# A residual by accumulated transposes, bo centred on VectorE, and a step table from GpSimd

### What does this kernel compute?

```python
h = layernorm(x)                                   # no gain
q, k = elu(h@Wq+bq)+1, elu(h@Wk+bk)+1; v = h@Wv+bv # per head
k = k / sqrt(sum(k*k) + 1e-6)
y = h + (q @ (k^T v)) @ Wo + bo
x1 = x + normalise(y)*gamma + beta
g = layernorm(x1); s = g @ w_router                # per token
top = the 768 of 1024 tokens with the largest s, per batch
out = x1 + where(top, gelu(g @ w_block), g)
```

### What was edited?

- y = h + qM is now an `is_transpose` matmul of hT with the identity that starts the bank, and the product with M accumulated on it. `back`, its fold and its copy go.
- h loses its column of ones (`norm_sb` gets a 129th column for the key matrix). The copies of hT add a column `lift` = 1 + centred bo; the squares of y and `y_gamma` take the 1 off again. VectorE makes `lift` and the fold's matrix `off_lift` from a broadcast bo in `lift_by_bo`.
- Wk and Wq are folded, waited for and copied apart, Wk first; Wv comes later.
- The step table is written by nine memsets on GpSimd, once, in place of two tables of eight ScalarE products each; VectorE's `rise` is 2 or 0 to fit the one table.
- A call of its own loads gelu's table on ScalarE after the last exponentials.
- BUSY, the number of idle matmuls at the start, goes from 11 to 8. The PSUM plan and the order of calls in all queues are new (not shown).

```diff
 # GpSimd
-            def back_masks():
-                ...
+            def step_table():
+                link(nc.gpsimd.memset(rise_by[:], 1.0 / LANES))
+                for i, step in enumerate(STEPS):
+                    part, at = SLOTS[i]
+                    last = nc.gpsimd.memset(rise_by[at:at + LANES, part, :], step / 2)
+                last.then_inc(steps_set, 1)
+                pool.wait_ge(steps_set, 1)
...
             roots1(1)
-            back_masks()
+            value_masks()
+            step_table()
             roots1(2)
 # ScalarE
-                nc.scalar.copy(hT[:, u], bank_of(("h", u))).then_inc(hT_done, 1)
+                nc.scalar.activation(hT[:, u], bank_of(("h", u)), ACT.Identity, bias=lift[:, 0:1]).then_inc(hT_done, 1)
...
-            def step_tables(n):
-                ...
-                    last = nc.scalar.mul(rise_by[at:at + LANES, n, part, :], ones16[at:at + LANES, :],
-                                         step / 2 if RISE_KINDS[n] == "A" else step)
+            def gelu_table():
+                nc.scalar.preload_act_table_set("gelu_apprx_tanh_and_others")
 # VectorE
+            def lift_by_bo():
+                dve.wait_ge(centre_set, 1)
+                dve.wait_ge(bo_in, 16)
+                nc.vector.scalar_tensor_tensor(out=bo_terms[:], in0=bo_all[:], scalar=1.0, in1=centre[:], op0=ALU.mult,
+                                               op1=ALU.mult, accum_out=bo_c[:, 0:1]).then_inc(bo_centred, 1)
+                dve.wait_ge(bo_centred, 1)
+                nc.vector.scalar_tensor_tensor(out=off_lift[:], in0=bo_c[:, 0:1].to_broadcast([P, P]), scalar=-1.0 / D,
+                                               in1=centre[:], op0=ALU.mult, op1=ALU.add).then_inc(off_lift_set, 1)
+                nc.vector.tensor_scalar(lift[:], bo_c[:], 1.0, None, ALU.add).then_inc(lift_set, 1)
...
             first_stats(0)
+            lift_by_bo()
             first_stats(1)
 # TensorE
-            def fold_qk():
-                ...
+            def fold_k():
+                ...
+                nc.tensor.matmul(o, mean[:], bias_rows[:, P:2 * P], start=True, stop=False)
+                pe.wait_ge(wk_in, 16)
+                pe.wait_ge(off_lift_set, 1)
+                nc.tensor.matmul(o, off_lift[:], w_sb[:, P:2 * P], start=False, stop=True).then_inc(wk_full, 1)
...
                 for t in range(TH):
                     o = y[:, t * P:(t + 1) * P]
-                    nc.tensor.matmul(o, qT[:, u, t * P:(t + 1) * P], M_sb[:, b], start=True, stop=False)
-                    last = nc.tensor.matmul(o, hT[:, u, t * P:(t + 1) * P], back[:], start=False, stop=True)
+                    nc.tensor.matmul(o, hT[:, u, t * P:(t + 1) * P], ident[:], is_transpose=True, start=True, stop=False)
+                    last = nc.tensor.matmul(o, qT[:, u, t * P:(t + 1) * P], M_sb[:, b], start=False, stop=True)
```

More of the change, by code:

```diff
@@ L281, in sum3_set @@
         def sum3_set(u):
-            by = [v for v in late if SUM_BY[v] == SUM_BY[u]]
-            return sum3_dve if SUM_BY[u] == "D" else sum3_act, by.index(u) + 1 if SUM_BY[u] == "D" else 2 * by.index(u) + 2
+            n = [v for v in late if SUM_BY[v] == SUM_BY[u]].index(u) + 1
+            return {"A": (sum3_act, 2 * n), "D": (sum3_dve, n), "P": (sum3_pool, n)}[SUM_BY[u]]
         def of_set(s):
@@ L356, in first_masks, with value_masks @@
                                              pattern=[[-1, P]], channel_multiplier=1))
[L357 to L361, removed]
-                nc.gpsimd.memset(last_row[:, D - 1:D], 1.0).then_inc(fold_set, 1)
-            def back_masks():
[L365 to L369, removed]
+                nc.gpsimd.tensor_scalar(centre[:], ident[:], 1.0, -1.0 / D, ALU.mult, ALU.add).then_inc(centre_set, 1)
+                nc.gpsimd.memset(mean[:], 1.0 / D).then_inc(mean_set, 1)
+                nc.gpsimd.memset(norm_sb[:, :, D:D + 1], 1.0)
+            def value_masks():
+                link(nc.gpsimd.memset(off_first[:], 0.0))
+                link(nc.gpsimd.affine_select(out=off_first[:], in_=off_first[:], compare_op=ALU.not_equal, fill=1.0, base=-1,
+                                             pattern=[[-1, P]], channel_multiplier=1))
+                link(nc.gpsimd.affine_select(out=off_first[:], in_=off_first[:], compare_op=ALU.not_equal, fill=-1.0, base=0,
+                                             pattern=[[0, P]], channel_multiplier=1))
+                nc.gpsimd.memset(off_first[:, D - 1:D], 0.0)
+                link(nc.gpsimd.memset(last_row[:], 0.0))
+                nc.gpsimd.memset(last_row[:, D - 1:D], 1.0).then_inc(fold_set, 1)
             def head_masks():
@@ L392, in rank_counts @@
             def rank_counts():
-                nc.gpsimd.memset(rise_by[:], 1.0 / LANES).then_inc(steps_zero, 1)
                 nc.gpsimd.iota(lanes_i[:], pattern=[[0, B], [1, LANES]], base=0, channel_multiplier=0)
[L395 to L399, removed]
+                for bs, up in ((slice(0, SIGNED), LANES // 2), (slice(SIGNED, B), 0)):
+                    n = bs.stop - bs.start
+                    if n:
+                        nc.gpsimd.iota(falls_i[:, bs], pattern=[[0, n], [1 - LANES, LANES]], base=LANES * (up - 1),
+                                       channel_multiplier=0)
+                        nc.gpsimd.iota(starts_i[:, bs], pattern=[[0, n], [1, LANES]], base=LANES * (up - 1),
+                                       channel_multiplier=0)
+                        last = nc.gpsimd.iota(ends_i[:, bs], pattern=[[0, n], [-1, LANES]], base=up - 1,
+                                              channel_multiplier=0)
+                last.then_inc(counts_set, 1)
+            def step_table():
[5 more added lines that the diff above has]
+                pool.wait_ge(steps_set, 1)
             def first_roots(h):
@@ L507, in _ @@
             norm_keys(0)
+            add_beta(2)
             head_masks()
-            add_beta(2)
+            add_beta(3)
+            add_beta(1)
             norm_keys(2)
-            add_beta(1)
             norm_keys(4)
@@ L532, in _ @@
             roots3(5)
+            gains3(2)
             roots2(7)
             shifts3(2)
-            gelu_sum(2)
             roots3(6)
             shifts3(3)
+            gains3(3)
             roots3(7)
+            gelu_sum(4)
+            gains3(4)
             shifts3(4)
[L540 to L545, removed]
+            gelu_sum(2)
+            gelu_sum(0)
             gelu_sum(1)
             gelu_sum(3)
+            gelu_sum(5)
+            gelu_sum(6)
             gelu_sum(7)
@@ L552, in _, with copy_wk, copy_wq @@
             nc.scalar.preload_act_table_set("natural_log_exp_and_others")
-            act.dma_start(w_sb[:, 0:P], wq).then_inc(qk_in, 16)
-            act.dma_start(w_sb[:, P:2 * P], wk).then_inc(qk_in, 16)
+            act.dma_start(w_sb[:, P:2 * P], wk).then_inc(wk_in, 16)
+            act.dma_start(bo_all[:], bo.partition_broadcast(P)).then_inc(bo_in, 16)
             act.wait_ge(bias_zero, 1)
[L556 to L561, removed]
+            act.dma_start(bias_rows[0:1, P:2 * P], bk.unsqueeze(0)).then_inc(bk_in, 16)
+            act.dma_start(w_sb[:, 0:P], wq).then_inc(wq_in, 16)
+            act.dma_start(bias_rows[0:1, 0:P], bq.unsqueeze(0)).then_inc(bq_in, 16)
+            act.dma_start(bias_rows[0:1, 2 * P:3 * P], bv.unsqueeze(0)).then_inc(bv_in, 16)
+            def copy_wk():
+                act.wait_ge(wk_full, 1)
+                nc.scalar.copy(w_c[:, P:2 * P], bank_of(("wk", 0))[:, 0:P]).then_inc(wk_set, 1)
+            def copy_wq():
+                act.wait_ge(wq_full, 1)
+                nc.scalar.copy(w_c[:, 0:P], bank_of(("wq", 0))[:, 0:P]).then_inc(wq_set, 1)
             def copy_wv():
@@ L671, in rank_rows @@
                 last.then_inc(rows_set, 1)
-            def step_tables(n):
-                act.wait_ge(steps_zero, 1)
-                act.wait_ge(rank_set, 1)
-                for i, step in enumerate(STEPS):
-                    part, at = SLOTS[i]
-                    last = nc.scalar.mul(rise_by[at:at + LANES, n, part, :], ones16[at:at + LANES, :],
-                                         step / 2 if RISE_KINDS[n] == "A" else step)
-                last.then_inc(steps_set, 1)
             def rise_lanes(s, i):
@@ L701, in _ @@
             rank_rows()
+            copy_wk()
             first_copy(0)
-            copy_qk()
             first_copy(1)
+            copy_wq()
             exp_k_half(0)
+            exp_q_half(0)
             copy_hT(1)
+            exp_k_half(1)
+            square_k(0)
+            copy_hT(2)
             copy_wv()
-            step_tables(0)
-            exp_k_half(1)
-            copy_hT(2)
-            square_k(0)
-            exp_q_half(0)
             copy_hT(3)
+            square_k(1)
@@ L714, in _ @@
             exp_q_half(1)
             exp_q_half(2)
-            square_k(1)
-            copy_back()
             exp_k_half(2)
```

(250 more changed lines are left out.)

361 lines of the change are left out of this document (152 added, 209 removed), and 19 rows, old and new, of the table BANK_USES.

### Where does the old version spend its time?

How to read it: one execution, slowest core, us unless ns; L and a number is a source line. 1 busy time by engine, 2 the same in 40 slices (tenths; PEclk the granted TensorE clock), 3 DMA queues, 4 the chain that set the end, 5 groups by cost and what they waited for, 6 DMA issues and landing times.

```text
span 86.4 us, 2431 instructions
## 1 busy us (share of the span) xinstructions
PE 76.8 (89%) x791; PEld 64.5 (75%) x791; DVE 74.3 (86%) x255; ACT 72.3 (84%) x253; POOL 55.4 (64%) x108
## 2 busy tenths in 40 slices
PE   4999978999999999999989999999999999977300
PEld 1357635959797998899979999898888888856200
DVE  4369999999999999899895998998979887999970
ACT  5284799999999999998995999767799878799940
POOL 5879686098980837359998898987866994030000
PEclk9999999999999999999999999999999985555555
DMA  0988967930899949400493000070070299949984
GB/s 6 286 249 268 379 238 222 404 106 11 93 141 124 131 50 145 56 0 0 54 145 44 0 8 0 1 124 0 11 119 2 42 175 181 191 117 196 337 313 163
DMA packets 9793, 11.09 MB, mean 128 GB/s; under 512 B 947, under 2 KB 6454, under 8 KB 9782
## 3 DMA queue, kind: packets, MB, share of 16 engines
q0 software_dynamic: 5312, 4.20, 36.3%
q1 hardware_dynamic: 4032, 6.49, 21.9%
q10 hardware_dynamic: 438, 0.26, 1.0%
HBM read 4.66 MB, written 2.10 MB: 78 GB/s over the span
## 4 chain that ended last, share of the span: by engine, by line
ACT 41%; PE 29%; POOL 16%; issue 5%; DVE 4%; DVEq 1%; ACTq 0%; POOLq 0%
ACT norm_sb L697 8%; PE bank L1418 7%; POOL r L445 6%; PE bank L1267 6%; ACT rise_by L678 6%; PE bank L1399 6%; ACT exp_k L596 5%; POOL r L461 5%; ACT k_sb L600 4%; ACT exp_q L592 4%; ACT norm_sb L578 4%; ACT hT L588 3%; PE bank L1431 3%; ACT norm_sb L628 3%; POOL xb_sb L429 2%
## 5 line engine op out<-in xcount | busy, mean ns | idle before, releaser
L697 ACT ACTIVATE norm_sb<-xb_sb,shift,gain 128x128 f32<-128x128 f32 x32 | 13.2, 481 | 0.1
L1376 PE MATMUL bank<-M_sb,qT 128*128 128x128 f32 x64 | 12.5, 277 | 0.0
L1377 PE MATMUL bank<-back,hT 128*128 128x128 f32 x64 | 12.4, 275 | 0.0
L483 POOL DMA_DIRECT2D x_sb<-xb_sb x8 | 7.7, 1298 | 4.7 <-ACT x_sb L652 4.7
L1418 PE MATMUL bank<-ones,reach 128*16 128x1 bf16 x256 | 9.9, 164 | 0.3
L955 DVE SCALAR_TENSOR_TENSOR xb_sb<-bank,r,xb_sb 128x128 f32<-128x128 f32 x32 | 9.0, 342 | 1.3 <-issue 1.3
L652 ACT ACTIVATE x_sb<-bank,r 128x128 f32<-128x128 f32 x32 | 9.6, 369 | 0.2
L1376 PEld LDWEIGHTS bank<-M_sb,qT 128*128 128x128 f32 x64 | 9.7, 192 | 0.0
L628 ACT ACTIVATE norm_sb<-bank 128x128 f32<-128x128 f32 x32 | 8.5, 287 | 1.5 <-PE bank L1377 1.3
L1377 PEld LDWEIGHTS bank<-back,hT 128*128 128x128 f32 x64 | 9.7, 192 | 0.0
L1399 PE MATMUL bank<-wz_c,hT 128*128 128x129 f32 x64 | 9.7, 286 | 0.0
(11 more groups left out here) (151 smaller groups left out, 214.3 us busy)
## 6 DMA issues: line engine op xcount, KB each, us to landing
xb_sb<-in_L_attn_x_dram SPq DMA_DIRECT2D x4, 512.0 KB, 5.0
xb_sb<-beta_sb POOLq DMA_DIRECT2D x4, 512.0 KB, 6.5
x_sb<-xb_sb POOLq DMA_DIRECT2D x8, 256.0 KB, 4.7
x_sb<-in_L_attn_x_dram SPq DMA_DIRECT2D x7, 256.0 KB, 5.8
out_dram<-x_sb SPq DMA_DIRECT2D x7, 256.0 KB, 2.1
x_sb<-in_L_attn_x_dram SPq DMA_DIRECT2D x2, 128.0 KB, 2.7
out_dram<-x_sb SPq DMA_DIRECT2D x1, 128.0 KB, 1.9
out_dram<-x_sb ACTq DMA_DIRECT2D x1, 128.0 KB, 1.9
```

Source lines behind the costliest of these rows:

```text
L697: last = nc.scalar.activation(norm_sb[:, t], xb_sb[:, t], ACT.Identity, bias=shift3[:, t:t + 1], scale=gain3[:, t:t + 1])
L1376: nc.tensor.matmul(o, qT[:, u, t * P:(t + 1) * P], M_sb[:, b], start=True, stop=False)
L1377: last = nc.tensor.matmul(o, hT[:, u, t * P:(t + 1) * P], back[:], start=False, stop=True)
```

### How long did it take before?

| | before |
|---|---|
| median of the runs | 88.5 us |
| span of the profiled execution | 86.4 us |
| PE busy | 76.8 us (89%) |
| DVE (VectorE) busy | 74.3 us (86%) |
| ACT (ScalarE) busy | 72.3 us (84%) |
| POOL (GpSimd) busy | 55.4 us (64%) |
| chain that ended last | ACT 41%, PE 29%, POOL 16%, issue 5%, DVE 4% |

### Did it help?

The edit cost 2.2% of the run time.

The changed kernel takes 90.45 us (median of 4 runs, 90.2 to 90.56) against 88.59 us before: 1.0215 times as long, 95% interval 1.0186 to 1.0244. The profiled execution took 90.56 us; its span is 88.5 us. So the change costs 1.9 us where a gain of 2.3 had been forecast.

What follows compares the result with a forecast made beforehand. The prediction took TensorE, VectorE and ScalarE as near full, with VectorE's idle time limiting the gain. From 88.5 us it credited 2.5 us, less 0.3 us for a later first tile, giving 86.2 us, range 84.2 to 88.2.

Steps and rivals of the forecast that it cites:

- Take off 0.3 us for a later first tile: At the start, VectorE waits for bo's broadcast before the second half of the first statistics: 0.3 us lost.
- a late start would be only a term in a sum: Start of the kernel: the later first tile enters the forecast only as 0.3 us taken off the credited 2.5 us.
- I credit 2.5 us: Work taken off ScalarE and TensorE gains 2.5 us: VectorE's 3.1 us idle in 28 us, less 0.6 us new work.
- The tail keeps its length and only starts earlier: End of the kernel: norm sums on ScalarE and merges on VectorE keep their length and only start earlier.
- 7.5 us less on TensorE: Second product of y, 12.4 us on TensorE, becomes 32 transposes taken as 4.9 us; most saved from 30 to 60 us.
- About 2 us of memsets and masks should fit: GpSimd, idle 2.58 us before the root at 17 us, should fit about 2 us of memsets and masks there.
- The way to slower: bo's late broadcast holds VectorE over 1 us, GpSimd masks delay roots, new orders cause waits: 89.3 us; slower, chance 0.14.
- The sum itself: Whole kernel: 88.5 us, with 2.5 us credited and 0.3 us taken off that gain, given as 86.2 us.

### Why was the prediction wrong?

The main cause is at the start, in loads. The changed kernel needs three loads early that are issued late: bo's broadcast, for which VectorE stood 2.52 us between the halves of its first statistics; Wq, now fourth on ScalarE's queue, landing at 8.0 us and folded ahead of the first transposes; and the router's weights, issued last by SyncE and landing at 18.9 us, now wanted by TensorE at 19 us where they were wanted at 27.5 us. With bo replaced by zeros, Wk and Wq loaded first and the router's weights loaded ahead of the second load of x (xb, 2 MB), and no call moved in any compute engine's queue, the kernel took 88.43 us in place of 90.45. That is the whole loss: against the kernel before the ratio is 0.9981 (interval 0.9956 to 1.0007).

Each load hid the next, and that is why taking one wait away did not show it. Without the wait for bo alone the kernel took 90.03 us, as TensorE then waited for Wq. With Wq on time as well it took 92.8 us, as TensorE then stood before the router's weights (5.41 us in the profiled run), which came at 21 us; bo's unused transfer, put beside them in that run, may have made them later. In the changed kernel itself TensorE stood only 0.15 us there. But in it and in all four of its variants that load these weights behind xb the product on them came no earlier than 18.99 us, and at 15.54 us with them ahead.

The loads are not the whole distance to the forecast. In the traces the changed kernel's first product of k^T h starts 3.65 us later than before (26.78 for 23.13 us), the stretch from there to the issue of the last store is 2.5 us shorter, and that store takes 1.0 us longer to land (2.9 for 1.9 us). With all three loads on time the product is still 1.4 us later than before (24.51 us), the stretch 2.6 us shorter, and the last landing 1.2 us longer (3.1 us): together nothing.

Point by point:

- **"Take off 0.3 us for a later first tile."** This term failed. The prediction saw that VectorE would wait for bo, but took 0.3 us from no row; the first copy of hT came 2.08 us later than before (9.28 for 7.20 us), and the first product of k^T h 3.65 us later. The transfers' table of the kernel before had the warning: weights of 64 KB that were issued later than Wq, beside the loads of x, took up to 6.1 us to land against its 2.7. Here bo took 4.9 and Wq, behind it, 5.7 us. The Trainium skill (DMA: Bandwidth & Descriptors, "Issuing engines are not separate DMA queues") says that transfers started by different engines run on the same 16 DMA engines and interleave. The trace agrees in so far as Wq, on ScalarE's queue, took 2.7 us when issued at 0.83 us and 5.7 us when issued at 2.30 us, among SyncE's loads of x; what its own queue added is not parted from that.
- **That a late start would be only a term in a sum.** The sum was right to carry it to the end in full; only the size was off. The kernel before with nothing but the changed order of ScalarE's loads, and a broadcast of bo that nobody reads, had its first copy of hT 1.12 us later and took 89.89 us, 1.2 us more.
- **"I credit 2.5 us" for work taken off ScalarE and TensorE, as far as VectorE has idle time.** The removal alone does not give it. The kernel before, with the transposes in y and the step tables on GpSimd, did 4.9 us less on ScalarE and 2.8 us less on TensorE between 8 and 70 us and took 88.5 us against 88.68 (0.9971, interval 0.9947 to 0.9995). VectorE's work was the same, 57.1 of 62 us. The chain of waits had run through the step tables for 6% of the span, but that was a share of the chain, not what comes back: with those pieces gone GpSimd's share of the chain rose from 16% to 21% and VectorE's from 4% to 10%. GpSimd had 4.6 us more to do in that run, as it wrote two tables, and may have kept some of the gain; that was not tried apart. In the changed kernel, with its new orders, the stretch that is 2.5 us shorter is as long a gain as was credited. How much of it comes from removed work and how much from the orders is open, so that the size came true there is luck as far as the runs show.
- **"The tail keeps its length and only starts earlier."** It did not. With all three loads on time the last store was issued 1.2 us ahead of the kernel before (82.93 for 84.12 us), yet the spans are alike at 86.4 us, since it took 3.1 us to land in place of 1.9. The seven stores of 256 KB took 2.9 us (median) for 2.1. Why was not tried.
- **"7.5 us less on TensorE."** Mis-sized. The 32 transposes in y are busy 8.8 us, not 4.9, since they alternate with products and do not overlap each other; along the chain a tile's second product took 0.22 us and its transpose takes 0.11, so 32 tiles give 3.5 us.
- **"About 2 us of memsets and masks should fit" on GpSimd.** Too small, and harmless: masks and table together took 3.9 us, the table alone 2.4, and VectorE waited 0.21 us for the root behind them.
- **The way to slower** named bo's late broadcast, with 89.3 us. The mechanism was right, and bo was indeed over 1 us late, but it was given a chance of 0.14 only, and the two loads beside it, Wq behind bo on the same queue and the router's weights, were not seen.
- **The sum itself** is off by 0.1 us: 88.5 less 2.5 plus 0.3 is 86.3 us, not 86.2. Nothing hangs on it.

One smaller loss was not foreseen at all. In the new orders VectorE's first product of k with its norms (from 24.36 us) and GpSimd's (from 24.42 us) begin together, and VectorE's took 2.32 us where 0.69 is usual; a later norm on VectorE, beside GpSimd's second product, took 1.06 us where 0.29 is. In the kernel before the first two products overlapped as well, but VectorE's began 0.20 us ahead: it took 0.69 us, and GpSimd's 1.71 against 1.07 in its other three. Kept apart at these two places, the engines gave 0.5 us (87.91 for 88.43) once the loads were on time, and nothing before that (90.7 us with the loads late). The Trainium skill (SBUF — State Buffer, "SBUF: two separate sides") says that the two engines share a port pair that the one who starts first holds for its whole instruction when VectorE reads two tensors from SBUF and GpSimd reads SBUF too. The trace of the kernel before agrees, and so does the norm after the change: it began 0.16 us after GpSimd's product and ended 0.14 us after it. The long product agrees only in part: it ended 0.56 us after GpSimd's, as if it had waited, but the profile has it 0.06 us ahead, and GpSimd's was long too (1.70 us).

So the change itself, without the late loads and with less of that meeting, is worth 0.8 us here (0.9918, interval 0.9892 to 0.9945), with bo left out. What keeps it from more stays open. The place to look first, not tried, is the landing of the stores at the end.

### What carries over to other kernels?

When a queue is reordered, list the loads that its first pieces wait for, with the place of each in its issuing queue: a 0.5 KB load behind 2 MB held TensorE for 5.41 us in one variant here, longer than the 3.5 us of its work that was saved. Where removing one wait gains nothing, look in the new trace for the next load on the chain before blaming the rest. A share of the chain says where the time passes now, not what comes back when that work goes. To see where a change of order gains and loses, compare the times of the same piece of work in both traces, as the busy share of a window does not tell.

### What did the runs show of the hardware?

- A 0.5 KB load took 8.5 to 9.6 us to land right behind the four xb loads of 512 KB issued in one go, 5.2 us in the kernel before, where the first of the four had been issued 4.5 us ahead of the rest, and 4.2 to 4.9 us ahead of all four. The 64 KB of Wq took 2.7 us as the first load on its queue and 5.7 us as the fourth.
- A product on VectorE with two inputs from SBUF took 2.32 us when one on GpSimd began within 0.06 us of it, and 0.69 us when it began 0.20 us ahead; GpSimd's took 1.70 and 1.71 us at these two places, 1.07 us elsewhere.
- In the run in which TensorE stood still for 5.41 us, until 21.11 us, the granted clock was 0.66 on average from 20 to 28 us, that is, partly at 1.2 GHz in place of 2.4; in the kernel before it was 1.00 there.
